# Layer 1's routed tiles as two 64-row parts in two column groups, with its scatter ahead of gate weights and tile table

### What is the reference?

```python
def _ffn(xn, rw, W1, W2):
    ms = jnp.mean(xn * xn, axis=-1, keepdims=True)
    h = xn * jax.lax.rsqrt(ms + RMS_EPS) * rw
    return jax.nn.silu(h @ W1) @ W2

gates = jax.nn.softmax(xf @ router_w, axis=-1)          # 14 routed experts
top_v, top_i = jax.lax.top_k(gates, TOP_K)              # TOP_K = 2
masked = jnp.zeros_like(gates).at[jnp.arange(N)[:, None], top_i].set(top_v)
masked = masked / (masked.sum(axis=-1, keepdims=True) + EPS)
routed = jax.vmap(lambda rw_, W1_, W2_: _ffn(xf, rw_, W1_, W2_))(rms_w, w1, w2)
routed_out = jnp.einsum('end,ne->nd', routed, masked)
shared = jax.vmap(lambda rw_, W1_, W2_: _ffn(xf, rw_, W1_, W2_))(rms_w_s, w1_s, w2_s).sum(0)
return (routed_out + shared).reshape(B, T, D)           # W1 is 256 x 512, W2 is 512 x 256
```

### What does the change do?

In layer 1 alone a tile becomes a pair of two 64-row parts, each of one expert: 39 pairs, 78 parts. Both products are issued as matmuls of 64 output partitions, alternating between the two halves of the array's columns. ScalarE scales the second part's first weights and copies its second weights to a fixed place. The routing computes the row positions ahead of the gate weights and the table, reads the ranks from PSUM, and takes the largest logits by groups inside the entry; the scatter waits for the positions only. The first dense block has a form of its own (`late_block`), three of its chunks inside the entry and five around the ranks. At the end the routed answers of the last four tiles are added before the dense output instead of after it. Layer 0 keeps its tiles of 128 rows.

```diff
+SEG = (P, P // 2)
+SEGS = tuple(P // n for n in SEG)
+HALF = P // 2
+def routed_tiles(l):
+    return -(-((TOPK * T + EXPERTS[l] * (SEG[l] - 1)) // SEG[l]) // SEGS[l])
+PAIRS = tuple(routed_tiles(l) for l in range(2))
+TILES = tuple(SEGS[l] * PAIRS[l] for l in range(2))
...
-        ROUTE_STEPS = (32, 37)
+        ROUTE_STEPS = (32, 36)
+        POS_STEP = (24, 23)
+        LATE_STEP = (20, 21, 22)
...
             def scatter(l):
-                pool.wait_ge(y.route, ROUTE_STEPS[l])
+                pool.wait_ge(y.route, POS_STEP[l])
...
 (ScalarE, routed)
+                    if l == 1 and st.has(W1_LAG):
+                        s, t = st.slot(W1_LAG), st.tile(W1_LAG)
+                        at = act.value_load(table[0:1, 0, bass.ds(t * 2 + 1, 1)], min_val=EXPERT_SLOT[1] * UNIT, max_val=top_at)
+                        after(act, y.h, st, W1_LAG, 2)
+                        for k in range(KC):
+                            i = nc.scalar.activation(q_w1[:, s, 1, k * HID:(k + 1) * HID], flat[:, bass.ds(at + k * HID, HID)],
+                                                     ACT.Copy, scale=rms_flat[:, bass.ds(at // (UNIT // KC) + k, 1)])
+                        i.then_inc(y.w1_too, 1)
...
-                            nc.scalar.activation(hid, ps[2 + s][:, :], ACT.Silu).then_inc(y.ha, 1)
+                            nc.scalar.activation(hid, ps[2 + s][:, :], ACT.Silu)
+                            if s == 0:
+                                nc.scalar.copy(spare[:, 0:W2_AT], flat[:, bass.ds(at + W2_AT, W2_AT)]).then_inc(y.ha, 1)
+                            else:
+                                nc.scalar.copy(spare[:, W2_AT:W2_AT + W2_AT // 2], flat[:, bass.ds(at + W2_AT, W2_AT // 2)])
+                                nc.scalar.copy(rot[:, :, :].rearrange("p k c -> p (k c)"),
+                                               flat[:, bass.ds(at + W2_AT + W2_AT // 2, W2_AT // 2)]).then_inc(y.ha, 1)
...
 (VectorE, entry of layer 1)
+                            dve.wait_ge(y.lgc, g + 1)
+                            for t in range(g * GROUP, (g + 1) * GROUP):
+                                i = V.max(top[:, t, :], logits[:, t, 0:WIDE[l]])
+                            i.then_inc(y.top, 1)
+                    if l == 1 and st.has(q + 6) and st.tile(q + 6) % GROUP == GROUP - 1:
+                        which_largest(st.tile(q + 6) // GROUP)
...
 (VectorE, queues: the ranks and positions now stand first, the gate weights and the table behind them)
+                else:
+                    dve.wait_ge(y.rank, 2)
+                    in_tile, before = (ps[a][:, 0:NT * E] for a in (1, 0))
...
+                assert ch.k == POS_STEP[l], ch.k
+
                 dve.wait_ge(y.expd, 1 + l)
+                scores = scratch[1][:, 5, 0:NT * E]
...
             (VectorE, end)
-            final(range(0, NT - GROUP))
+            for t in range(NT - GROUP):
+                final(t, True)
             for t in range(NT - GROUP, NT):
+                final(t, False)
+            for t in range(NT - GROUP, NT):
+                dve.wait_ge(s_fin, (t + 1) * FINAL_STEPS)
                 add_dense(t)
-                final([t])
...
 (TensorE, entry of layer 1)
+                    if l == 1 and st.k in LATE_STEP:
+                        late_chunk(LATE_STEP.index(st.k))
...
+            def late_block():
+                y = L[1]
+                for c in range(len(LATE_STEP), 2 * HC):
+                    if c == 5:
+                        rank(1)
+                    late_chunk(c)
+                for j in range(GROUP):
+                    for c in range(2 * HC):
+                        if j == 0:
+                            pe.wait_ge(y.da, c + 1)
+                        at = W2_AT + (c % HC) * D
+                        m = mm(ps[LATE_OUT[j]][:, 0:D], hid_late[:, c, j * P:(j + 1) * P], units[:, DENSE_SLOT[1] + c // HC, at:at + D],
+                               start=(c == 0), stop=(c == 2 * HC - 1))
+                    m.then_inc(y.do, 1)
...
 (TensorE, routed)
+                    if l == 1 and st.k % 2 == 0:
+                        if st.has(1):
+                            turn_rows(st, 1)
+                        if st.has(0):
+                            turn_rows(st, 0)
...
-                        for c in range(HC):
-                            for k in range(KC):
-                                i = mm(ps[2 + s][:, c * P:(c + 1) * P], q_w1[:, s, k * HID + c * P:k * HID + (c + 1) * P],
-                                       q_col[:, s, k, :], start=(k == 0), stop=(k == KC - 1))
+                        for a in range(SEGS[l]):
+                            of = slice(a * SEG[l], (a + 1) * SEG[l])
+                            for c in range(HC):
+                                for k in range(KC):
+                                    for j in range(SEGS[l]):
+                                        to = slice(j * SEG[l], (j + 1) * SEG[l])
+                                        at = k * HID + c * P + j * SEG[l]
+                                        i = mm(ps[2 + s][to, c * P + a * SEG[l]:c * P + (a + 1) * SEG[l]],
+                                               q_w1[:, s, a, at:at + SEG[l]], q_col[:, s, k, of], start=(k == 0), stop=(k == KC - 1))
...
+                                mm(ps[6 + s][0:HALF, 0:D], q_hidc[:, s, c, 0:HALF], flat[:, bass.ds(w2_at + c * D, D)],
                                    start=(c == 0), stop=(c == HC - 1))
+                                i = mm(ps[6 + s][HALF:P, 0:D], q_hidc[:, s, c, HALF:P], second_w2(s, c),
+                                       start=(c == 0), stop=(c == HC - 1))
...
             entry(1)
-            dense(1, [0], rank)
+            late_block()
+            pe.wait_ge(L[1].doc, 1 + GROUP)
             dense(1, range(1, DENSE_BEFORE[1]))
+            pe.wait_ge(L[1].route, ROUTE_STEPS[1])
             routed(1)
```

More of the change, by code:

```diff
@@ L54 @@
 EXPERT_SLOT = (10, 2)
[L57 to L62 removed]
+SEG = (P, P // 2)
[5 more added lines that the diff above has]
+TILES = tuple(SEGS[l] * PAIRS[l] for l in range(2))
+assert all(n % 2 for n in PAIRS)
 E1, E2, E3, E4, E5, E6, E7, E8, E9, E10, E11, E12, E13, E14 = (
@@ L189, in sem @@
             return ctx.enter_context(nc.semaphore(name))
-        queue = [nc.dram_tensor(f"queue{l}", (TILES[l] * P, D), F32, kind="Internal").ap() for l in range(2)]
-        answer = [nc.dram_tensor(f"answer{l}", (TILES[l] * P, D), F32, kind="Internal").ap() for l in range(2)]
+        queue = [nc.dram_tensor(f"queue{l}", (PAIRS[l] * P, D), F32, kind="Internal").ap() for l in range(2)]
+        answer = [nc.dram_tensor(f"answer{l}", (PAIRS[l] * P, D), F32, kind="Internal").ap() for l in range(2)]
         wbot_dram = nc.dram_tensor("wbot", (B, D, D), F32, kind="Internal").ap()
@@ L275, in two_layers, with rows_of, second_w2 @@
         hid_col = ring[:, :].rearrange("p (c t) -> p c t", c=2 * HC)
[L277 to L287, removed]
+        def rows_of(first, n):
+            return z_all[:, first:first + n, :].rearrange("p s d -> p (s d)")
+        q_col = rows_of(6, 2).rearrange("p (s k t) -> p s k t", s=2, k=KC)
+        q_hidc = rows_of(8, 4).rearrange("p (s c t) -> p s c t", s=2, c=HC)
+        q_out = z_all[:, 12:14, :]
+        q_row = z_all[:, 14:16, :]
+        q_w1 = ring[:, :].rearrange("p (s a n) -> p s a n", s=2, a=2)
+        spare = rows_of(0, 6)
+        def second_w2(s, c):
+            if s == 1 and c >= HC // 2:
+                return rot[:, c - HC // 2, :]
+            at = (s * HC + c) * D
+            return spare[:, at:at + D]
         flat = units[:, :, :].rearrange("p s n -> p (s n)")
@@ L560, in step @@
                         load_masked(st.k - 2)
-                    if st.has(STORE_LAG):
-                        s, t = st.slot(STORE_LAG), st.tile(STORE_LAG)
+                    if st.has(STORE_LAG + l):
+                        s, t = st.slot(STORE_LAG + l), st.tile(STORE_LAG + l)
                         sp.wait_ge(y.oc, t + 1)
                         sp.dma_start(answer[l][bass.ds(t * P, P), :], q_out[:, s, :]).then_inc(y.ostore[s], 16)
-                pipeline(sp, TILES[l], STORE_LAG, step)
+                pipeline(sp, PAIRS[l], STORE_LAG + l, step)
             routed(0)
@@ L766, in step @@
                                              bias=ab1[:, c:c + 1]).then_inc(y.da, 1)
+                    if l == 1 and st.k - 1 in LATE_STEP:
+                        late_silu(LATE_STEP.index(st.k - 1))
                     g, odd = divmod(st.k - SQUARE_AT - 1, 2)
@@ L845, in routed @@
                     act.wait_ge(s_res, NT)
-                pipeline(act, TILES[l], STORE_LAG, step)
+                else:
+                    for u in range(EXPERT_SLOT[1], SLOTS):
+                        act.wait_ge(s_unit1[u], 16)
+                    act.wait_ge(y.do, GROUP * DENSE_BEFORE[1])
+                pipeline(act, PAIRS[l], STORE_LAG, step)
             def dense(l, blocks, after_routed, between=None):
                 y = L[l]
```

(157 more changed lines are left out.)

106 lines of the change are left out of this document (67 added, 39 removed).

### What did one profiled run look like?

The page is one execution under the profiler, slowest core; times in us unless marked ns, Lnnn a source line. Parts: engine busy times, 40 slices in busy tenths (PEclk is TensorE's granted clock), DMA queues, the critical chain, the costliest instruction groups (busy, mean ns, idle before and its releaser), DMA issues.

```text
span 693.5 us, 12856 instructions
## 1 busy us (share of the span) xinstructions
PE 664.8 (96%) x3643; PEld 540.5 (78%) x3644; DVE 337.2 (49%) x908; ACT 169.4 (24%) x377; POOL 180.2 (26%) x239
## 2 busy tenths in 40 slices
PE   8799999989999999999989889989999999999997
PEld 6576678778999999556768647579999999996756
DVE  5655896646544444407477480024444444441063
ACT  1355412212222222031146540201111111111120
POOL 2542377105000000476023307720000000002770
PEclk9999999999999999999999999999999999999999
DMA  8996532472222221379730244221122222221361
GB/s 324 393 388 198 185 129 100 160 274 83 68 68 76 68 68 61 104 213 380 297 122 1 97 208 160 106 76 62 61 76 68 68 76 68 68 68 56 104 188 46
DMA packets 60429, 93.88 MB, mean 135 GB/s; under 512 B 9712, under 2 KB 51568, under 8 KB 57072
## 3 DMA queue, kind: packets, MB, share of 16 engines
q1 hardware_dynamic: 54256, 76.73, 32.0%
q0 software_dynamic: 6144, 16.79, 7.7%
HBM read 59.42 MB, written 34.08 MB: 135 GB/s over the span
## 4 chain that ended last, share of the span: by engine, by line
PE 90%; SPq 3%; DVE 3%; DMA 2%; issue 1%; ACT 1%; DVEq 0%; POOL 0%; ACTq 0%
PE ps L1596 21%; PE ps L1612 21%; PE ps L1652 14%; PE ps L1640 14%; PE ps L1364 5%; PE ps L1520 4%; PE ps L1432 3%; PE ps L1488 2%; PE ps L1503 2%; PE ps L1467 2%; DMA units<-in_units 2%; SPq L504 1%; PE ps L1574 1%; DVE units L1136 1%; DMA z_all<-queue 1%
## 5 line engine op out<-in xcount | busy, mean ns | idle before, releaser
L1596 PEld LDWEIGHTS ps<-ring 128*128 128x128 f32 x1312 | 160.4, 193 | 8.8 <-issue 3.1
L1596 PE MATMUL ps<-ring 128*128 128x128 f32 x1312 | 161.4, 277 | 4.0 <-DVE ring L1229 2.4
L1612 PE MATMUL ps<-units,ring 128*128 x656 | 155.3, 380 | 1.0 <-ACT ring L837 0.5
L1612 PEld LDWEIGHTS ps<-units,ring 128*128 128x128 f32 x656 | 118.3, 190 | 14.7 <-issue 2.0
L697 POOL DMA_INDIRECT z_all<-answer,pos_i x32 | 31.3, 977 | 306.0 <-DMA answer<-ring 296.8
L1652 PE MATMUL ps<-units,ring 128*128 128x256 f32 x448 | 99.6, 384 | 2.2 <-issue 2.2
L1640 PE MATMUL ps<-znt,units 128*128 (+1 forms) x224 | 98.6, 597 | 2.2 <-DVE units L1205 1.0
L1652 PEld LDWEIGHTS ps<-units,ring 128*128 128x128 f32 x448 | 86.2, 193 | 17.6 <-issue 5.9
L1640 PEld LDWEIGHTS ps<-znt,units 128*128 128x128 f32 x224 | 42.6, 192 | 54.2 <-issue 53.2
L672 POOL DMA_INDIRECT queue<-z_all,pos_i x64 | 66.8, 1044 | 60.1 <-DVE table L1083 41.2
L1229 DVE TENSOR_SCALAR ring<-units,col 128x512 f32 x90 | 39.7, 483 | 64.6 <-PE ps L1596 50.7
(11 more groups left out here) (169 smaller groups left out, 653.1 us busy)
## 6 DMA issues: line engine op xcount, KB each, us to landing
units<-in_units SPq DMA_DIRECT2D x24, 1024.0 KB, 12.3
z_all<-queue SPq DMA_DIRECT2D x82, 128.0 KB, 2.0
answer<-ring SPq DMA_DIRECT2D x82, 128.0 KB, 1.7
queue<-units SPq DMA_DIRECT2D x1, 5760.0 KB, 19.9
queue<-ring SPq DMA_DIRECT2D x1, 4736.0 KB, 31.9
units<-in_x_cols SPq DMA_DIRECT2D x4, 512.0 KB, 8.9
res<-in_x_rows SPq DMA_DIRECT2D x4, 512.0 KB, 10.8
units<-in_w1c SPq DMA_DIRECT2D x4, 512.0 KB, 5.3
```

The source lines that it names most:

```text
L1596: i = mm(ps[2 + s][:, c * P:(c + 1) * P], q_w1[:, s, k * HID + c * P:k * HID + (c + 1) * P], q_col[:, s, k, :], start=(k == 0), stop=(k == ...
L1612: i = mm(ps[6 + s][:, 0:D], q_hidc[:, s, c, :], flat[:, bass.ds(at + W2_AT + c * D, D)], start=(c == 0), stop=(c == HC - 1))
```

### How fast was the old version?

| | before |
|---|---|
| median of three runs | 692.64 us |
| profiled execution, own time | 695.27 us |
| its span in the trace | 693.5 us |
| TensorE busy | 664.8 us (96%) |
| VectorE busy | 337.2 us (49%) |
| ScalarE busy | 169.4 us (24%) |
| GpSimd busy | 180.2 us (26%) |
| hidden product of both layers' tiles (L1596) | 161.4 us, 21% of the chain |
| output product of both layers' tiles (L1612) | 155.3 us, 21% of the chain |

### Did it help?

The kernel now needs 2.5% less time.

The changed kernel takes 676.84 us (median of four runs, 674.53 to 678.47) against 693.53 us for the kernel before in the same session: a ratio of 0.9747, 95% interval 0.9718 to 0.9776. The profiled execution took 677.51 us, its span is 675.7 us.

The account below looks back on a forecast made before the run. The prediction took TensorE as the limit in layer 1's routed stage. From 692.6 us it took 12 for the pairs, 7 for the routing and 1 for the end, about 672 us, range 659 to 702.

Parts of the forecast that it names:

- That a pair would cost about 4.0 us: Layer 1's routed stage on TensorE: a pair takes about 4.0 us, so 39 pairs take 156 us, 12 us less.
- The hidden product of a pair was put at 1.95 us: Pair's hidden products on TensorE: 64 passes of 64 columns with 64 loads of 64 columns, estimated at 1.95 us.
- bounds of 1.5 and 3 us: Pair's hidden products: about 1.5 us at the router's start distance of 23 ns, about 3 us at twice that.
- The 0.1 us for changing between whole array and halves: TensorE in each pair: switching between whole array and halves adds 0.1 us to the pair's cost.
- That loads might serialise and end near 728 us: Hidden products: serial 64-column loads take 3.4 us, a pair 5.4, the stage 211; slower by over 0.5% had chance 0.19.
- That ScalarE's extra scaling and copies stay hidden: ScalarE in the routed stage: two weight scalings and a 1,024-column copy, about 3 us a pair with SiLU, just hidden.
- That the routing would bring 7 us: Layer 1's routing: without table, weights, twelve of sixteen maxima and rank copies, the scatter's wait shrinks by 7 us.
- TensorE keeps up, since one dense block has moved ahead: TensorE before layer 1's routed stage: it is ready in time, so routed products begin about 7 us before 463.35.
- That the new end brings about 1 us: End of the kernel: final adds placed ahead of the last block give about 1 us.

### Why the prediction came out right, and where a term was off

The forecast was 672 us, in a range of 659 to 702; measured were 676.84 us, from 693.53. The main cause is the one forecast: the routed stage of layer 1, where TensorE is the limit, runs 39 pairs of 64-row parts at 3.96 us each instead of 45 tiles of 128 rows at 3.74. From first hidden product to last answer copied it takes 156.9 us instead of 170.6, 13.7 us of the 17.8 between the two profiled spans. With the 128-row tiles alone put back the stage took 170.0 us again and the kernel 688.29.

*That a pair would cost about 4.0 us.* Right in its mechanism and close in its size. The mechanism, two column groups at work at once, was read from one small product of the kernel before, the router's, in four column groups, whose 16 passes of 128 columns end in 0.64 us, where the hidden product's passes cost 0.11 us each. The size rests on less. The hidden product of a pair was put at 1.95 us, a choice between bounds of 1.5 and 3 us with no working shown, and measures 1.86 to 2.02; that it came this close is partly luck. The lower bound took 0.27 us off the router's 0.64, a figure that the rows named for it do not show, though single passes of 128 columns in the trace do take 0.27 us. The 0.1 us for changing between whole array and halves had no row behind it. In the runs four transposes take 0.59 us between pairs and 0.44 between 128-row tiles, and the hidden product behind them takes 2.02 us instead of 1.86; that is 0.31 us for two pairs, 0.16 for one, and whether the change of shape is its cause was not tested. The output product stayed at 1.73.

The runs show why a pair is so cheap. With the same matmuls issued one column half after the other, a pass of 64 columns costs 52 ns instead of 29 to 32, a pair 5.20 us, the kernel 723.53 us. With matmuls over the whole width and 64 streamed columns, a pass costs as much as one of 128 columns, 110 to 116 ns, and the kernel takes 752.34 us: the weight load then sets the pace. The Trainium skill, on the page "TensorE: Matmul & The Clock Gate" in its section on packing small matmuls, says that matmuls placed in different tiles of the array, column tiles among them, run concurrently, which the pair's 64 passes in about 1.9 us bear out. In its section on LDWEIGHTS the same page of the Trainium skill puts a load at the number of its columns divided by 1.2, in ns, so 107 ns for 128 columns, an estimate that the 110 to 116 ns of a pass here roughly agree with.

*That loads might serialise and end near 728 us.* This was the way to a slower kernel, and it did not happen, as the loads alternate between the halves too. It was a real danger. With one half after the other the kernel took 723.53 us and with the hidden product over the whole width 752.34 us, 29 and 58 us over the kernel before.

*That ScalarE's extra scaling and copies stay hidden.* Right: in the running stage it waits 1.2 us of each pair for TensorE's hidden product.

*That the routing would bring 7 us.* Too much by 2.9 us. From the last logits to the scatter it takes 6.9 us less, and with the scatter made to wait for weights and table again the kernel took 682.06 us, 5.2 us more, with TensorE waiting 10.1 us for the first queue tile. But the step "TensorE keeps up, since one dense block has moved ahead" left out what the moving costs: three chunks of that block stand inside the entry, 1.72 us each on TensorE, and make it 2.2 us longer (49.65 instead of 47.47 us). With these chunks behind the entry it took 47.53 us, but the first hidden product came no earlier, 108.47 us after the entry's start against 108.41, as TensorE then ended the dense block later. Another 0.6 us is lost between scatter and first product. So the stage begins 4.1 us earlier counted from the entry, not 7.

*That the new end brings about 1 us.* Right in size, 0.9 us from last answer copied to the end. It holds 1.3 us less behind TensorE's last product and 0.3 us more ahead of it, where TensorE now waits for VectorE's adds, which wait for the last gathered rows; the forecast did not have this second part.

The terms then are -13.7 for the stage (forecast -12), -4.1 for the routing (forecast -7) and -0.9 for the end (forecast -1), in all -18.7 us; the profiled executions differ by 17.8, as the changed one reached layer 1 a microsecond later. Between medians it is 16.7 us, and executions of one kernel spread over about 4 us.

### What carries over to other kernels?

Where groups of rows must be padded to whole tiles, count passes of TensorE, not tiles: half-size parts pay if both the loads and the streams of two halves run side by side, which needs the right order of issue as much as the right shapes. A small product elsewhere in the same kernel that already uses column groups is a good price list for such a change. Work moved ahead into a stage that looks idle is not free there if it stands in the queue of an engine that the stage's own chain passes through.

### What did the runs show of the hardware?

TensorE's waits of 3.6 and 1.7 us ahead of the stage cost more than themselves: the granted clock fell from 1.00 to 0.50, that is from 2.4 to 1.2 GHz, and was at 1.00 again from 466 us. The first 128 passes took 6.46 us instead of the 4.21 us that they took with three more chunks of the dense block between the entry and the stage, so that TensorE waited for 0.5 and 1.8 us alone, and the stage 156.9 us instead of 154.6. The kernel before paid for its own waits of 0.5 and 2.4 us: its mean clock was 0.70 from 463.3 to 466.3 us and 0.74 from there to 469.5, and its first two hidden products took 2.68 and 2.76 us, a later one 1.95. So the clock is no part of what the pairs gain. A bit of useful work put in front of a wait may be worth more than the same work done earlier; whether it is here, by 673.90 against 676.84 us, the intervals leave open.

The clock does not always come back as soon as TensorE is busy again. With the hidden product as matmuls over the whole width, TensorE was busy without a gap from 458.6 us, and the granted clock stood at 0.50 up to 474.4 us; in the changed kernel the products began at 460.2 us and the clock was back by 466.
